# Plain attention: routing's transposes and logits stand where a weighting stood, and some groups are weighted whole behind the next period's scores

### Which function is being tuned?

```python
x = x + _L0_attn_b_ref(_layernorm(x), Wq, Wk, Wv)      # the plain attention
x = x + _L0_ffn_ref(_layernorm(x), router_w, w1, b1, w2, b2)

# _L0_attn_b_ref: 16 heads of 8
energy = jnp.einsum('nhqd,nhkd->nhqk', q, k)
attn = jax.nn.softmax(energy / jnp.sqrt(jnp.float32(hd)), axis=3)
out = jnp.einsum('nhql,nhld->nhqd', attn, v)

# _L0_ffn_ref begins with the routing
scores = jax.nn.softmax(jnp.einsum('bsd,ed->bse', x, router_w), axis=-1)
gate_vals, sel_idx = jax.lax.top_k(jnp.swapaxes(scores, 1, 2), capacity)
```

### What was edited?

In the lent halves the transposes move from the start of period 14 (before its scores) to its end, in the place of its weighting; the logits move from the start of period 17 to the end of period 18, again in the place of the weighting. The groups of periods 13 and 14, and of 17 and 18, are weighed whole in 13 and 17. Wherever a group is weighed whole, the scores for the row maxima of the next period are issued ahead of that weighting; this holds for period 3 of every half too, where the next period's scores formerly came behind the weighting. VectorE copies the logits, and frees the bank, at period 19 and no longer at 17.

```diff
+            TURNED, LOGITS = [NP * h + 14 for h in LENT], [NP * h + 18 for h in LENT]
...
+            def weighed_whole(t):
+
+                return t % NP == 3 or t + 1 in TURNED or t + 1 in LOGITS
...
-                        scores_first = scores and t >= NP and t % NP in (4, 5)
-                        if t - 3 in step_at:
-                            h, at = divmod(t - 3, NP)
-                            if h in LENT and at == 11:
-                                bank_free(ahead_of["lent", h])
+                        scores_first = scores and t >= NP and t % NP == 5
+                        scores_done = scores and weighed_whole(t - 1)
+                        if t - 3 in step_at and (t - 3) // NP not in LENT:
                             next(steps)
...
-                        if scores and not scores_first:
+                        if scores and not scores_first and not scores_done:
                             scores_free(w)
                             score(w, 1)
...
-                        if scores and not scores_first:
+                        if scores and not scores_first and not scores_done:
                             score(w, 0)
+                        if weighed_whole(t) and w + 1 < LAST:
+                            scores_free(w + 1)
+                            score(w + 1, 1)
+                            score(w + 1, 0)
+                        if t in TURNED:
+                            bank_free(ahead_of["lent", t // NP])
+                            next(steps)
+                        if t in LOGITS:
+                            next(steps)
...
-                            if t % NP in (3, 4):
-                                if half == 0:
-                                    weigh(quad, 0)
-                                    weigh(quad, 1)
-                            else:
+                            if weighed_whole(t):
+                                weigh(quad, 0)
+                                weigh(quad, 1)
+                            elif not weighed_whole(t - 1):
                                 weigh(quad, half)
...
                     steps = routed.vector(e)
...
-                        if t - 3 in step_at:
+                        if t - 3 in step_at and t - 3 not in last_of:
                             next(steps)
-                            if t - 3 in last_of:
-                                e.sem_inc(s_lent, 1)
+                        if t - 1 in LOGITS:
+                            next(steps)
+                            e.sem_inc(s_lent, 1)
```

### What did one profiled run look like?

One profiled execution on the slowest core, in us unless ns is written; L12 is line 12 of the kernel. 1 busy time (PEld: TensorE's weight loads), 2 busy tenths in 40 slices (PEclk: granted clock), 3 DMA queues, 4 the chain that ended last, 5 costly groups with the idle time before them and its releaser, 6 DMA issues. The chain is left out here.

```text
span 1897.6 us, 40850 instructions
## 1 busy us (share of the span) xinstructions
PE 1712.8 (90%) x15061; PEld 898.7 (47%) x15061; DVE 1393.9 (73%) x3096; ACT 1150.4 (61%) x2320; POOL 628.6 (33%) x937
## 2 busy tenths in 40 slices
PE   5689999999999988799568999999999999887995
PEld 2356666666666556575322222222233333365662
DVE  6666766767778837743579999999988999667431
ACT  3436666666666554232237999999988888742221
POOL 2312212222211237677540000001510244167773
PEclk9779999999999989988878999999999999899887
DMA  5642762741663016233230000000020000063334
GB/s 169 172 69 41 132 116 42 132 99 22 120 120 86 3 38 142 31 65 40 67 142 9 29 26 19 19 22 32 20 63 19 30 19 3 13 156 37 63 43 83
DMA packets 108008, 120.97 MB, mean 64 GB/s; under 512 B 14361, under 2 KB 72961, under 8 KB 107809
## 3 DMA queue, kind: packets, MB, share of 16 engines
q1 hardware_dynamic: 82784, 100.16, 22.4%
q0 software_dynamic: 24192, 17.38, 6.8%
q10 hardware_dynamic: 832, 0.81, 0.2%
HBM read 81.71 MB, written 35.65 MB: 62 GB/s over the span
## 5 line engine op out<-in xcount | busy, mean ns | idle before, releaser
L1298 DVE TENSOR_REDUCE mx<-wide 128x2 f32<-128x1024 f32 x512 | 597.8, 1218 | 20.8 <-PE wide L1185 12.7
L1341 ACT ACTIVATE pT<-bank 128x512 f32<-128x512 f32 x1024 | 555.7, 596 | 80.5 <-PE bank L1178 66.8
L909 ACT ACTIVATE pT<-bank 128x512 f32<-128x512 f32 (+3 forms) x768 | 344.3, 490 | 249.5 <-PE bank L753 240.0
L1178 PE MATMUL bank<-q_st,k_st 51*128 51x512 bf16 x1024 | 330.7, 390 | 10.3 <-ACT pT L1341 2.7
L869 DVE TENSOR_REDUCE mx<-wide 128x1 f32<-128x640 f32 (+3 forms) x256 | 256.6, 1021 | 98.7 <-PE wide L768 86.9
L1185 PE MATMUL wide<-k_st,q_st 48*128 48x512 bf16 x1024 | 310.5, 398 | 16.8 <-DVE mx L1298 13.6
L1194 PE MATMUL bank<-pT,vst 128*32 128x256 f32 x4096 | 324.4, 395 | 0.1
L753 PE MATMUL bank<-q_st,k_st 122*128 122x512 f32 (+3 forms) x768 | 298.1, 398 | 6.6 <-ACT pT L909 4.8
L760 PE MATMUL wide<-k_st,q_st 120*128 120x512 f32 (+3 forms) x768 | 271.1, 370 | 14.4 <-PEq L357 5.9
L2071 POOL DMA_INDIRECT acc_rows<-yg,idx x128 | 201.9, 1577 | 72.0 <-DVE yg L2310 37.6
L950 POOL TENSOR_SCALAR_AFFINE_SELECT pT<-pT 128x512 f32<-128x512 f32 x128 | 81.4, 636 | 342.2 <-ACT pT L909 342.2
(11 more groups left out here) (357 smaller groups left out, 2056.2 us busy)
## 6 DMA issues: line engine op xcount, KB each, us to landing
q_st<-rope_split SPq DMA_DIRECT2D x60, 256.0 KB
k_st<-rope_split SPq DMA_DIRECT2D x60, 256.0 KB
qk_split<-parts SPq DMA_DIRECT2D x8, 1024.0 KB
q_st<-qk_split SPq DMA_DIRECT2D x96, 64.0 KB
k_st<-qk_split SPq DMA_DIRECT2D x96, 64.0 KB
qk_parts<-parts SPq DMA_DIRECT2D x8, 768.0 KB, 4.6
acc_rows<-x_sb SPq DMA_DIRECT2D x4, 1024.0 KB, 9.3
x_sb<-acc_rows SPq DMA_DIRECT2D x8, 512.0 KB, 4.2
```

What stands on the lines that cost most here:

```text
L909: e.activation(pT[:, u % NPB, q0:HALF], bank[place_of[u]][:, q0:HALF], ACT.Exp, scale=scale).then_inc(s_p, 1)
L1178: e.matmul(bank[place_of[u]][:, :], k_st[at][64 * r:64 * r + KROW, jj, kc * P:(kc + 1) * P], q_st[at][64 * r:64 * r + KROW, jj, J * HALF:( ...
L1298: e.tensor_reduce(mx[G % 2][:, kh, pair:GH:2, c], wide[w % 2][:, :].rearrange("p (r k) -> p r k", r=2), AX.X, ALU.max).then_inc(s_sf, 1)
L1341: e.activation(pT[:, u % NPB, :], bank[place_of[u]][:, :], ACT.Exp, scale=scale).then_inc(s_p, 1)
```

### How long did it take before?

| what | value |
|---|---|
| time, median of 3 | 1894.91 us |
| the profiled execution: its time, its span | 1899.35 us, 1897.6 us |
| busy PE, DVE, ACT, POOL | 90%, 73%, 61%, 33% of the span |
| row maxima, L1298 DVE | 512 of 1218 ns, first and last start 975.3 and 1618.6 us; idle before them 20.8 us, 12.7 of it until PE L1185 (in 19 places) |
| exponentials, L1341 ACT | 1024 of 596 ns |
| query by key scores, L1185 PE | 1024; idle before them until DVE L1298: 46.2 us in 67 places |
| the routing's transposes of one lent half, L1918 PE | 4, together 0.66 us |
| the routing's logits of one lent half, L1925 PE | 8, together 1.06 us |
| granted clock, 1001 to 1364 and 1400 to 1618 us | 0.98 and 1.00 |

### What did the forecast say?

VectorE's row maxima were taken to bound the plain attention. 1.3 us for five lent halves plus 0.7 us made about 2 us more, 0.1%: 1896.5 us, with a range of 1889.5 to 1903.

### Faster or slower?

New time over old: 1.0047, so close to no change.

The changed kernel is slower. It takes 1905.43 us, the median of nine runs (1899.69 to 1911.06), beside 1897.17 us of the kernel before, the median of ten (1893.90 to 1900.08): a ratio of 1.0047, with a 95% interval of 1.0033 to 1.0061, about 9 us (the two medians by themselves stand 8.3 us apart). The prediction was 1896.5 us, with 1903 as its upper bound.

The account below looks back on a forecast made before the run.

Parts of the forecast that it names:

- VectorE bounds the attention, and TensorE waits for it: Plain attention: VectorE's row maxima follow without a gap in ordinary halves, TensorE waits for them; only five lent halves hold VectorE up.
- The other halves cost 0 to 0.05 us each: Period 3 outside lent halves: TensorE waits about 0.3 us, turning ends just in time; 0 to 0.05 us a half, under 1.5 in all.
- The risk that the prediction named: Ordinary halves: the turning comes 0.2 us late instead, 6 us slower; slower by over 0.2% was given a chance of 0.28.
- A lent half grows by 0.25 us: Lent halves, periods 14 to 19: ScalarE idles some 0.45 us longer behind a whole weighting; each half 0.25 us longer.
- Five lent halves alike: All five lent halves were reckoned the same, each 0.25 us longer: 1.3 us for five.
- The gain: Gaps around transposes and logits, 1.39 us in each of five lent halves: 7 us in all at most, little of it expected.

### Why was the prediction wrong?

The prediction was 2 us slower, within 0.2% (1896.5 us; the kernel before at 1894.91 us and its sum of 2 us give 1896.9), and the kernel became about 9 us slower (1905.4 for 1897.2 us, a ratio of 1.0047).

The main cause of the measured outcome is a wait of TensorE in period 3 of every half. The scores of period 4 now go ahead of a whole weighting; they need the wide tile that VectorE is still reading, and TensorE stands still for some 0.3 us with the weighting, four tiles and the turning of the sum behind it. With this part alone in the kernel before, the attention took 7.7 us longer in the trace (651.0 for 643.3 us) and the kernel was slower by 0.31% (0.18 to 0.45%); ordinary halves were 19.67 us for 19.36. The place is on the path that sets the end: with 0.23 us of useless matmul work added there to the kernel before, and nothing else changed, every ordinary half grew by 0.22 us. In halves 25 to 27, where VectorE has work of the routing besides, the same added work cost nothing and the wait still cost 0.34 us; with half of the weighting put ahead of the scores, so that TensorE does not stand still, it cost nothing there either.

**VectorE bounds the attention, and TensorE waits for it: half right.** It holds for most of a half. Around a half's end TensorE has the whole weighting, the turning and the tiles, and in an ordinary half both engines are on the path: the half grew by what TensorE's way from period 3 to period 6 grew, 0.22 us with two score matmuls added, 0.24 with half of the weighting put first, 0.31 in the change and 0.93 with the next tiles put ahead too. No gap in VectorE's rows does not mean slack behind it: with the added pair of matmuls VectorE's maximum of period 4 waited 0.31 us at once, so its scores had been just in time and not ahead.

**The other halves cost 0 to 0.05 us each: wrong, and the step that failed.** The prediction saw the 0.3 us of waiting and then asked only whether the turning comes in time for VectorE's reciprocal. It does; the reciprocal never waited. But the layout stopped one step early. The tiles of period 4 reached ScalarE later, the second tile of period 5, which waited for ScalarE's bank before as well (the joined row of the two is 0.81 us long both times), came later by as much, so did the next weighting and the scores of period 6, and VectorE's maximum of period 6 started 0.30 us later behind the one ahead of it. That is 0.31 us in each ordinary half, 5.1 us in seventeen, where under 1.5 us had been counted for all. The risk that the prediction named, 0.2 us a half and 6 us in all, came true in its size but not by its mechanism: it had the turning come late, and it was the scores.

**A lent half grows by 0.25 us: right for three of five.** The maxima of periods 15 and 16 come later because ScalarE stands idle behind the whole weighting, 1.09 us and no longer 0.78 (0.31 us more, where 0.45 had been expected), and two banks are all it can be fed from. Halves 20 to 22 grew by 0.31 us each, half 19 by 0.01. With the routing moved and period 3 left as it was, lent halves took 22.09 us for 21.78, 0.31 more. With period 3 alone changed they took 22.11. The two parts of the change do not add there.

**Five lent halves alike: wrong.** In half 23 there are no transposes; the routing's softmax runs there, and its exponential stands in ScalarE's order behind the tiles that the whole weighting holds back. VectorE waited 1.99 us for it instead of 0.77, and the half took 24.88 us for 21.92. With only half 23 put back as before it took 22.03 us, and the attention 2.4 us less, so the order inside this half costs it nearly all of the 3.0 us. The longer wait for the exponential is 1.2 us of that; how the rest divides between the whole weighting of period 17 and TensorE's clock, which fell there for some 3 us, no run shows.

**The gain.** The most that it could win was put at 7 us, the gaps around transposes and logits in the five lent halves. Only four of them have these gaps, 5.6 us together; the rows that were read as half 23 are of half 22. None of it came; the gaps grew from 1.39 to 2.16 us in a lent half. One gain came where it was not looked for: half 18 took 22.35 us for 23.39, with a maximum fewer waiting for 1.06 us. How much of this is the order, and how much the clock (next but one section), stays open.

### What carries over to other kernels?

Before an operation is put ahead of a long one on an in-order engine, ask what it waits for at that moment: here 0.3 us of waiting, moved in front of 1.0 us of work, held back everything that the other two engines were to be fed with. When a delay is followed through a kernel whose engines feed each other in rings, go round the ring until it is absorbed or comes back to the bounding engine, and not only to its next use. Where a busy engine's rows show no gap, its feeder may be just in time rather than ahead; a bit of useless work added at that place tells which. Such a test speaks of work and of the halves where it was read: in halves 25 to 27 here it cost nothing, and the moved wait still cost 0.34 us.

### What did the runs show of the hardware?

TensorE's granted clock fell to half, the lower of its two levels (1.2 GHz), in places that a row of waits precedes. Windows of the changed kernel in half 23 (stretch us, its length, PE busy, granted clock, DMA share, GB/s):

```profile
1490.00:1492.00 2.00, 1.22 (x11) 0.83 0.21 59
1492.00:1494.00 2.00, 2.00 (x14) 0.50 0.19 64
1494.00:1496.00 2.00, 1.83 (x19) 0.82 0.21 82
```

TensorE had waited 0.78 and 1.00 us shortly ahead. The same half of the kernel that weighs half a group ahead of the scores in period 3, with the same routing and much the same waits, shows 1.00 throughout and took 24.23 us for 24.88; so the clock may be worth some 0.6 us of the 3. In half 18 it is the kernel before that fell:

```profile
1380.00:1382.00 2.00, 1.03 (x11) 0.97 0.00 0
1382.00:1384.00 2.00, 2.00 (x20) 0.50 0.00 0
1384.00:1386.00 2.00, 2.00 (x16) 0.68 0.00 0
```

It had waited 2.71 us for ScalarE ahead of it. Its whole weighting then took 1.82 us and not 1.07. The changed kernel had the same wait of 2.71 us at the same place and kept 1.00. The fall lay in the profiles of the kernel before, of the routing moved alone and of the two score matmuls added (half 18: 23.4 to 23.8 us), in that with the tiles ahead too, and, later in the half, in that of half a weighting first; it was absent from the change, from period 3 alone and from half 23 as before (22.35 us). So about 1 us of this half goes with the clock, and these runs do not tell whether the change kept it up or only met another moment. (The Trainium skill, "TensorE: Matmul & The Clock Gate", section "What's actually happening", has the clock set by how busy the engine has lately been; the waits ahead of each fall fit that, and the wait in the changed kernel that no fall follows shows that the length of one wait does not decide alone.)

A change-over between kinds of matmul had a price of its own here. A weighting started 0.32 us behind a pair of scores, where a next pair starts after 0.23 us, and a whole weighting took 1.00 us in one piece and 1.14 us in two.
